# A graph network's first edge pass: groups of step columns in two PSUM banks, with the products of one row in bf16

**Profiler page.** The page is one execution under the profiler, slowest core; times in us unless marked ns, Lnnn a source line. Parts: engine busy times, 40 slices in busy tenths (PEclk is TensorE's granted clock), DMA queues, the critical chain, the costliest instruction groups (busy, mean ns, idle before and its releaser), DMA issues. The chain is left out here.

```text
span 5716.4 us, 104783 instructions
## 1 busy us (share of the span) xinstructions
PE 4382.4 (77%) x33518; PEld 3294.7 (58%) x33518; DVE 3825.8 (67%) x7688; ACT 1945.5 (34%) x4445; POOL 4010.8 (70%) x4125
## 2 busy tenths in 40 slices
PE   5687877777877776677788778778773799999499
PEld 4566766666766664566666667657652322222299
DVE  4222766666666424688778778778665699999755
ACT  1111333333333112222222222222121499999501
POOL 4766777777777775777777777777774377877444
PEclk8555877777677655666666665665555799999799
DMA  6845666666666543555555555555541443443397
GB/s 161 169 134 149 193 186 180 185 181 178 182 180 180 156 133 81 138 153 154 155 159 155 151 162 158 153 154 156 148 129 42 129 131 122 130 126 103 128 360 291
DMA packets 897044, 902.75 MB, mean 158 GB/s; under 512 B 635823, under 2 KB 779479, under 8 KB 880372
## 3 DMA queue, kind: packets, MB, share of 16 engines
q1 hardware_dynamic: 568404, 708.29, 39.2%
q0 software_dynamic: 115488, 115.45, 10.3%
q10 hardware_dynamic: 212608, 72.31, 5.5%
HBM read 656.88 MB, written 239.54 MB: 157 GB/s over the span
## 5 line engine op out<-in xcount | busy, mean ns | idle before, releaser
L507 POOL DMA_INDIRECT mlp_G<-mlp_src,src_cols x1612 | 1528.1, 948 | 566.4 <-issue 484.7
L507 POOL DMA_INDIRECT gatv_G<-gatv_src,src_cols x1612 | 1527.9, 948 | 532.7 <-issue 487.3
L871 PE MATMUL gatv_z<-attr_w,gatv_attrT 112*128 112x448 f32 x462 | 395.6, 957 | 453.3 <-DVE gatv_msg L597 437.0
L553 DVE TENSOR_TENSOR mlp_zs<-mlp_z,mlp_G 128x448 f32<-128x448 f32 x231 | 143.9, 623 | 861.4 <-DMA mlp_G<-mlp_src,src_cols 657.1
L871 PE MATMUL mlp_z<-attr_w,mlp_attrT 128*128 128x256 f32 (+1 forms) x924 | 423.9, 554 | 312.1 <-DVE mlp_hot L526 240.3
L2205 POOL TENSOR_TENSOR keys<-src_lo,gsoft_ring 128x512 f32<-128x512 f32 (+1 forms) x448 | 504.5, 1132 | 184.5 <-ACT src_lo L2348 174.6
L2270 PE MATMUL gsoft_acc<-keys,masks 128*64 128x512 f32 (+1 forms) x1568 | 555.8, 616 | 80.7 <-DVE keys L2444 43.8
L911 PEld LDWEIGHTS gatv_sums<-gatv_msg,gatv_same 128*128 128x128 f32 x3234 | 584.6, 277 | 0.1
L911 PE MATMUL gatv_sums<-gatv_msg,gatv_same 128*128 128x68 f32 x3234 | 583.2, 357 | 0.0
L911 PE MATMUL mlp_sums<-mlp_zs,mlp_same 128*128 128x64 f32 x3234 | 558.1, 343 | 2.2 <-ACT mlp_out_rows L756 2.2
L2434 DVE SCALAR_TENSOR_TENSOR src_lo<-gsoft_above,gsoft_steep,work 128x512 f32<-128x512 f32 (+1 forms) x784 | 541.2, 726 | 23.2 <-ACT src_lo L2348 18.0
(11 more groups left out here) (481 smaller groups left out, 8799.3 us busy)
## 6 DMA issues: line engine op xcount, KB each, us to landing
mean_block<-blocks SPq DMA_DIRECT2D x62, 1568.0 KB
gsoft_ring<-blocks SPq DMA_DIRECT2D x105, 896.0 KB, 4.9
sums_gatv<-gatv_out_rows SPq DMA_DIRECT2D x231, 252.0 KB
mlp_rel<-rel_rows SPq DMA_DIRECT2D x116, 448.0 KB
gatv_rel<-rel_rows SPq DMA_DIRECT2D x116, 448.0 KB
sums_mlp<-mlp_out_rows SPq DMA_DIRECT2D x231, 224.0 KB
blocks<-masks SPq DMA_DIRECT2D x31, 1568.0 KB
blocks<-work SPq DMA_DIRECT2D x31, 1568.0 KB
```

Source lines behind the costliest of these rows:

```text
L507: pool.indirect_dma_start(out=G[:, b.gq, j * L.gathered:(j + 1) * L.gathered], out_offset=None, in_=L.gather_table, in_offset=bass.Indirec ...
L553: nc.vector.tensor_tensor(total.rearrange("p (b w) -> p b w", w=w), made.rearrange("p (b w) -> p b w", w=w), Gv[:, b.gq, :, L.gathered - w ...
L871: pe.matmul(z[b.q % 2][:, t0 * w:(t0 + nt) * w], attrT[0:nt * ax, b.four, b.c % FOUR, g, :], S["attr_w"][ax][0:nt * ax, 0:nt * w], start=T ...
```

**Timings so far.**

| | before |
|---|---|
| median of 3 runs (lowest to highest) | 5727.08 us (5719.15 to 5727.69) |
| profiled execution: time, span | 5718.07 us, 5716.4 us |
| busy over the span: TensorE, VectorE, ScalarE, GpSimd | 77%, 67%, 34%, 70% |
| granted TensorE clock, mean of the span | 0.711 |
| gathers of the first pass (L507): count, busy, mean | 1612, 1528.1 us, 948 ns |

**Reference program.**

```python
def _L0_gnn_ref(node_feats, edge_feats, src, dst, W1, b1, W2, b2):
    x = jnp.concatenate([node_feats[src], node_feats[dst], edge_feats], axis=1)
    m = jnp.maximum(x @ W1 + b1, 0.0) @ W2 + b2
    return jax.ops.segment_sum(m, dst, num_segments=N_NODES)
...
x = _layernorm(x + _L0_gnn_ref(x, edge_attr_32, src, dst, ...), axis=-1)
x = _layernorm(x + _L1_gnn_ref(x, edge_index, edge_attr_16, ...), axis=-1)
x = _layernorm(x + _L2_gnn_ref(x, edge_index, L2_gnn_W, L2_gnn_a), axis=-1)
x = _layernorm(x + _L3_gnn_ref(x, src, dst), axis=-1)
```

**Patch.** Two things change for the 62 groups. The groups with odd numbers go to `build_ps` as before, those with even numbers to columns 128 to 511 of `count_ps`, and a group's products wait for the copies of the group two before it. The operands of the last two products (`ones_row`, `minus_lanes`, `minus_steps`) are bf16 in place of f32. Before the edges of a portion are summed into `count_ps`, TensorE waits for the portion's copies.

```diff
-            one_bf = sb("one_bf", [P, 1], BF16)
+            one_bf, ones_row = sb("one_bf", [P, 1], BF16), sb("ones_row", [1, P], BF16)
...
-            minus_steps = sb("minus_steps", [1, SB])
-            minus_lanes = sb("minus_lanes", [1, P])
+            minus_steps = sb("minus_steps", [1, SB], BF16)
+            minus_lanes = sb("minus_lanes", [1, P], BF16)
...
+        def group_cols(q):
+
+            return build_ps[:, 0:3 * P] if q % 2 else count_ps[:, P:4 * P]
...
                     v.memset(one_bf[:, :], 1.0)
+                    v.memset(ones_row[:, :], 1.0)
...
-                        act.activation(to, build_ps[:, a * P:(a + 1) * P], ACT.Copy).then_inc(cols_copied, 1)
+                        act.activation(to, group_cols(q)[:, a * P:(a + 1) * P], ACT.Copy).then_inc(cols_copied, 1)
...
                         pe.wait_ge(keys_made, h + 1)
+                        wait(pe, cols_copied, 3 * (k + m))
...
-                    wait(pe, cols_copied, 3 * q)
-                    hot_tiles = tile_hot[:, g, :]
-                    pe.matmul(build_ps[:, 0:P], step_rows[:, g, 0:P], hot_tiles, start=True, stop=True)
-                    pe.matmul(build_ps[:, P:2 * P], step_rows[:, g, P:2 * P], hot_tiles, start=True, stop=True)
-                    pe.matmul(build_ps[:, 2 * P:3 * P], step_rows[:, g, 2 * P:3 * P], hot_tiles, start=True, stop=False)
-                    pe.matmul(build_ps[:, 2 * P:3 * P], step_rows[:, g, 3 * P:4 * P], hot_tiles, start=False, stop=False)
-                    pe.matmul(build_ps[:, 2 * P:3 * P], S["ones"][0:1, :], minus_lanes[:, :], start=False, stop=False)
-                    pe.matmul(build_ps[:, 2 * P:3 * P], S["ones"][0:1, :],
+                    wait(pe, cols_copied, 3 * (q - 1))
+                    hot_tiles, to = tile_hot[:, g, :], group_cols(q)
+                    pe.matmul(to[:, 0:P], step_rows[:, g, 0:P], hot_tiles, start=True, stop=True)
+                    pe.matmul(to[:, P:2 * P], step_rows[:, g, P:2 * P], hot_tiles, start=True, stop=True)
+                    pe.matmul(to[:, 2 * P:3 * P], step_rows[:, g, 2 * P:3 * P], hot_tiles, start=True, stop=False)
+                    pe.matmul(to[:, 2 * P:3 * P], step_rows[:, g, 3 * P:4 * P], hot_tiles, start=False, stop=False)
+                    pe.matmul(to[:, 2 * P:3 * P], ones_row[:, :], minus_lanes[:, :], start=False, stop=False)
+                    pe.matmul(to[:, 2 * P:3 * P], ones_row[:, :],
                               minus_steps[:, q:q + 1].to_broadcast([1, P]), start=False, stop=True
                               ).then_inc(groups_made, 1)
```

**Effect.** New time over old: 0.9943, so faster.

The changed kernel took 5687.53 us (median of 6 runs, 5683.85 to 5691.31) where the kernel before, run beside it, took 5720.4 us (median of 6 runs, 5715.9 to 5727.69): 32.9 us less. The ratio is 0.9943, with a 95% interval of 0.9934 to 0.9953, so the kernel is faster by 27 to 38 us.

What follows compares the result with a forecast made beforehand. GpSimd's gathers were taken to bound the first edge pass once its waits for z went: 5727 - 39 = 5688 us, set at 5687 us because two of three runs lie near the top; range 5672 to 5708 us.

Steps and rivals of the forecast that it cites:

- the gathers set the pace outside this stretch: First edge pass: where nothing holds them up, GpSimd's gathers bound it, 1.24 us each, 8.7 us for a batch's seven.
- the 93 us taken from TensorE: TensorE's queue: 1.5 us less per group over 62 groups, said not to be the gain itself.
- A group was put at 1.0 us: Groups of columns on TensorE: estimated 1.0 us per group after the change, against 2.53 us from copy to copy before.
- The gain was put at 39 us: First edge pass: of GpSimd's 40.6 us of waits for z from 216 to 600 us, 39 us come back.
- Later work shifts earlier unchanged: Work after the regained waits: starts earlier but is otherwise unchanged, so the 39 us carry through to the total time.
- 8 us of waits and 20 us less of products: Each portion of the first pass: waits some 8 us, 20 us less of products ahead of z, so 39 us return.
- The way to slower: Next portion's loads collide with gathers: some 40 last 2.05 us, not 0.94, waits remain; 44 us more, 5771 us; slower 0.02.
- four passes: Column groups on TensorE: the last two of a group's six products, in f32, each run as four passes.

**Why the prediction was right.**

The main cause: the 62 groups held z up in TensorE's queue. VectorE's adds of batches with four groups ahead of them came up to 15.3 us apart, where the seven gathers of a batch take 8.7 us, and between batch 12 and batch 48 the pass fell 61 us behind. GpSimd may run six batches ahead; this lead covered 24 us, and the gathers lost the other 37 us, which the trace shows as 40.6 us of waits from 216 to 600 us (nine waits, each with the 0.3 us that GpSimd takes before any gather). The change cuts a group from 2.53 to 0.86 us; the waits fall to 0.3 us, and the last gather of the pass begins 36.4 us earlier. With the bf16 operands alone, all groups in one bank, a group took 1.71 us and the kernel was 26 us (19 to 38) faster than before. Where ScalarE's extra copies then put the delay back as idle time of TensorE, 2.46 us per group with the f32 products still gone, 20.4 us of waits returned, the last gather began 19.8 us later, and 15.6 us (11 to 24) of the gain were left.

Point by point:

- That the gathers set the pace outside this stretch was right: 161 gathers began between 1000 and 1200 us before and after, and after the change VectorE's adds wait for gathered rows within the stretch too (139.9 us in 29 waits from 216 to 600 us, where there was no such wait before).
- That the gain is not the 93 us taken from TensorE but only the waits of GpSimd was right, and it is the point that carried the forecast: 32.9 us were gained. It also means that the change does more than is needed. With the bf16 operands alone the kernel was 26 us faster and with the two banks alone 29 us (17 to 36), at 1.7 us a group each.
- A group was put at 1.0 us and took 0.86 us. This mattered little, since even 1.7 us ends the waits.
- The gain was put at 39 us and came out as 32.9 us (27 to 38), and the term that was too large is the share of the waits that reaches the end. The waits for z in the whole first pass fell by 41.2 us (46.2 to 5.0, 21 waits to 10). Of that, 3.4 us stayed as issue time (484.7 to 488.1 us), about 0.3 us for each wait that went, and the gathers themselves took 2.0 us longer in all (1528.1 to 1530.1 us), which leaves the 36.4 us at the pass's end when the 0.5 us earlier start of the gathers is counted. The two profiled executions differ by less, 26.8 us, for the reason in the next point. The time itself came to 5687.53 us with 5687 us forecast; that it is so close is partly owed to the median of the kernel before, which was 5727.08 us over three runs and 5720.4 us over six runs.
- "Later work shifts earlier unchanged" holds for the rest of the kernel within 1.5 us, but not for the second pass over the edges: 2027.8 us before and 2035.9 us after from its first to its last gather. Other kernels' traces have 2023.7 us (the kernel before with one batch less of lead), 2029.8 to 2030.0 us (the bf16 operands alone, the two banks alone, and the change with 15 more products in each group) and 2033.8 us (ScalarE's extra copies). The change edits nothing that runs there. Whether the 8 us belong to it or vary from execution to execution stays open.
- The reason given for nearly all waits going was that each portion has 8 us of waits and 20 us less of products. That step was right in its outcome and too simple in its form: the portions aren't separate. In the kernel before, the add behind the last four groups of a portion began 43.6, 56.5 and 65.5 us after its batch's first gather in the first three portions, so what the pass falls behind is carried over. With one batch less of lead the kernel before lost 9.4 us (4 to 15), about the 8.7 us of a batch once, where separate portions would have cost that in each of four.
- The way to slower, gathers that collide with the loads of the next portion, is there in traces but small: the longest gather between 216 and 600 us went from 2.05 to 2.50 us, and all gathers of the pass together took 2.0 us more.
- The forecast called the f32 products four passes. The trace doesn't show that count: it records two rows for each of them, and two such products took 1.23 us in the kernel before (401.77 to 402.99 us), some 0.6 us each, where the bf16 products ahead of them start 0.11 us apart. The Trainium skill, "FP8 and Floating Point Precision", section "TensorE Precision Notes", gives four passes for true FP32; no run here counts them.

**What to carry to other kernels.**

When one engine runs ahead of the others by a fixed number of buffers, side work in the consumer's queue costs the producer nothing until all that the consumer has fallen behind exceeds that lead: here 8 and 15 us behind, with either part of the change alone, left about 1 us of waits. Beyond it each microsecond costs about one: 43 us behind in place of 61 cost the gathers 20 us in place of 37. So add up what the consumer falls behind over the whole stretch, compare it with the lead, and expect only the producer's waits to come back, not the work that is taken away. Once they are gone, a second change to the same side work added nothing that these runs could measure, and a delay that is to be put back for a test should be idle time, since work on TensorE can change its clock.

**What was not expected of the hardware.**

More work on TensorE raised its clock. With 15 more products in each of the 62 groups, 930 in all, the kernel took 5680.22 us, 0.9942 (0.9926 to 0.9959) of the kernel before, and the change without them has 0.9943 (0.9934 to 0.9953). The granted clock in four windows from 216 to 515 us was 0.77 to 0.82, where it is 0.56 to 0.61 without them: the stretch is now more at the upper of the two levels (2.4 GHz) than at the lower (1.2 GHz). In the trace with the extra products, the sixteen that begin at 349.14 us took 1.89 us, those that begin at 359.08 us 1.06 us; the 14 products of a batch's sums took 3.23 us at the lower level (343.63 us) and 1.75 us at the upper (357.49 us). The Trainium skill, "TensorE: Matmul & The Clock Gate", section "What's actually happening", says that the throttled state is the default and that activity lifts it; this trace agrees, 0.77 where products fill the gaps against 0.60 where they don't. In this kernel the higher clock gained nothing further that the runs could measure: the waits were gone already (0.9 us with the extra products, 0.3 us without), and the gathers set the pace.
